# Float32 products of x itself, channel sums in four column groups, spread by GpSimd

**Trace summary.** The page is one execution under the profiler, slowest core; times in us unless marked ns, Lnnn a source line. Parts: engine busy times, 40 slices in busy tenths (PEclk is TensorE's granted clock), DMA queues, the critical chain, the costliest instruction groups (busy, mean ns, idle before and its releaser), DMA issues.

```text
span 128.0 us, 2213 instructions; the slowest of 8 cores (124.7 to 128.0 us)
## 1 busy us (share of the span) xinstructions
PE 114.3 (89%) x676; PEld 102.1 (80%) x676; DVE 108.1 (84%) x267; ACT 102.1 (80%) x171; POOL 98.5 (77%) x58
## 2 busy tenths in 40 slices
PE   4997998997899899989999999999998999998930
PEld 4775674786899799879898989998997979997720
DVE  1225965999969999999999999999999988889990
ACT  4219879999859999999999989999899999644400
POOL 5000079999749999999999998999999899996000
PEclk9999999999679999999999999999999999999995
DMA  3989999999810946991085564388919409599996
GB/s 89 232 261 308 337 326 341 301 364 332 313 46 0 183 186 119 207 343 73 0 161 205 109 147 189 122 161 167 344 73 177 192 0 187 113 284 251 354 409 254
DMA packets 6699, 26.42 MB, mean 206 GB/s; under 512 B 800, under 2 KB 800, under 8 KB 6688
## 3 DMA queue, kind: packets, MB, share of 16 engines
q1 hardware_dynamic: 5040, 19.79, 43.6%
q0 software_dynamic: 1648, 6.50, 26.6%
HBM read 10.36 MB, written 9.44 MB: 155 GB/s over the span
## 4 chain that ended last, share of the span: by engine, by line
DVE 43%; PE 21%; issue 12%; DMA 10%; ACT 8%; SPq 2%; DVEq 0%; ACTq 0%
DVE z_ps L717 16%; DVE x_sb L725 11%; PE z_ps L588 10%; DMA x_sb<-x 10%; PE s_ps L567 9%; DVE s_sb L647 6%; DVE y_sb L717 4%; ACT act_junk L405 3%; ACT x_hi L389 3%; ACT s_sb L427 2%; PE s_ps L558 2%; SPq L349 1%; DVE beta L697 1%; DVE mean_w L679 1%; DVE stat_ps L689 1%
## 5 line engine op out<-in xcount | busy, mean ns | idle before, releaser
L468 POOL TENSOR_TENSOR x_lo<-x_sb,x_hi 128x1152 fp32r<-128x1152 f32 x29 | 79.8, 2833 | 3.0 <-PE z_ps L588 2.5
L427 ACT ACTIVATE s_sb<-s_ps,s_bias,inv_var 128x1152 f32<-128x1152 f32 x26 | 34.1, 1310 | 8.2 <-PE s_ps L567 3.4
L717 DVE SCALAR_TENSOR_TENSOR z_ps<-z_ps,beta,s_sb 128x576 f32<-128x576 f32 x42 | 34.4, 819 | 2.1 <-PE z_ps L588 1.0
L405 ACT ACTIVATE act_junk<-x_sb 128x1152 bf16<-128x1152 f32 x30 | 34.6, 1155 | 0.7 <-DMA x_sb<-x 0.7
L725 DVE TENSOR_TENSOR x_sb<-z_ps,x_sb 128x576 f32<-128x576 f32 x42 | 31.8, 756 | 0.8
L588 PE MATMUL z_ps<-x_hi,wt_hi 128*128 128x288 f32 x116 | 27.6, 320 | 3.9 <-DVE x_sb L725 3.0
L588 PEld LDWEIGHTS z_ps<-x_hi,wt_hi 128*128 128x128 f32 x116 | 19.2, 190 | 8.0 <-DVE x_sb L725 6.6
L588 PE MATMUL z_ps<-x_lo,wt_hi 128*128 128x288 f32 x116 | 25.1, 298 | 0.0
L588 PE MATMUL z_ps<-x_hi,wt_lo 128*128 128x288 f32 x116 | 25.0, 297 | 0.0
L567 PE MATMUL s_ps<-x_hi,ones 128*128 128x384 f32 x87 | 22.0, 362 | 1.4 <-DVE s_sb L647 0.9
L567 PE MATMUL s_ps<-x_lo,ones 128*128 128x384 f32 x87 | 20.2, 340 | 0.0
(11 more groups left out here) (61 smaller groups left out, 111.5 us busy)
## 6 DMA issues: line engine op xcount, KB each, us to landing
x_sb<-x SPq DMA_DIRECT2D x16, 576.0 KB, 17.0
out<-x_sb SPq DMA_DIRECT2D x15, 576.0 KB, 3.2
x_sb<-y_sb POOLq DMA_DIRECT2D x11, 576.0 KB, 5.2
w_in<-w SPq DMA_DIRECT2D x2, 448.0 KB, 9.1
out<-x_sb SPq DMA_DIRECT2D x2, 288.0 KB, 3.0
b_in<-b POOLq DMA_DIRECT2D x2, 3.5 KB, 8.0
```

The lines of the kernel that those rows point to most:

```text
L405: nc.scalar.activation(act_junk[:, n % 2], x_sb[:, g], ACT.Square, accum_out=to).then_inc(squared, 1)
L427: nc.scalar.activation(thirds(s_sb[:, p % S_RING]), s_ps[:, :, 0:S_COLS], ACT.Identity, scale=inv_var[:, column:column + 1], bias=s_bias[: ...
L468: nc.gpsimd.tensor_tensor(lo_of(p), x_sb[:, g], hi_of(layer, g).bitcast(F32), ALU.subtract).then_inc(lo_ready, 1)
L717: nc.vector.scalar_tensor_tensor(out=to, in0=z, scalar=beta[:, column:column + 1], in1=unit_of(s_sb[:, p % S_RING], a), op0=ALU.add, op1=A ...
```

**Timings so far.**

| what | value |
|---|---|
| time, median of 3 runs | 129.27 us (128.76 to 130.03) |
| time of the profiled execution | 129.75 us |
| its span on the slowest core | 128.0 us |
| TensorE matmul, busy | 114.3 us (89%) |
| VectorE, busy | 108.1 us (84%) |
| ScalarE, busy | 102.1 us (80%) |
| GpSimd, busy | 98.5 us (77%) |
| chain that ended last, by engine | VectorE 43%, TensorE 21%, issue 12%, DMA 10%, ScalarE 8% |
| VectorE accumulator reads, x24 | 3.4 us |
| VectorE busy in 0 to 14 us | 5.03 us |
| VectorE busy in 50 to 80 us | 28.98 us; TensorE 28.68, ScalarE 29.25, GpSimd 29.42 us |
| granted TensorE clock, mean of a core | 0.977 to 0.99 |

**Task.**

```python
def _L0_conv_ref(x, offsets, tumor_center, kernel_w, kernel_b):
    ...
    kern = jnp.einsum('bchw,fc->bfhw', x, kernel_w) + kernel_b[None, :, None, None]
    kern = kern.reshape(B, O, K, H, W)
    out = jnp.einsum('bchw,bokhw->bohw', x, kern)
    return out
...
def _gn(v, G=32, eps=1e-5):
    B_, H_, W_, C_ = v.shape
    g = v.reshape(B_, H_, W_, G, C_ // G)
    m = jnp.mean(g, axis=(1, 2, 4), keepdims=True)
    s = jnp.var(g, axis=(1, 2, 4), keepdims=True)
    return ((g - m) / jnp.sqrt(s + eps)).reshape(v.shape)
...
x = x + _L0_conv_ref(_gn(x), L0_conv_offsets, L0_conv_tumor_center, L0_conv_kernel_w, L0_conv_kernel_b)
x = x + _L1_conv_ref(_gn(x), L1_conv_offsets, L1_conv_tumor_center, L1_conv_kernel_w, L1_conv_kernel_b)
```

**Modification.**

- x_hi, x_lo and the split of W are gone. Every product multiplies x_sb by wt in float32.
- The channel sum uses a matrix of 32 columns. Four matmuls of 288 columns each write to their own 32 partitions of one PSUM bank, so that each quarter of the pixels lies in its own 32 partitions.
- ScalarE copies this 128x288 tile to s_rows, with the sum of x as its accumulated output, and later scales it there. GpSimd's partition_broadcast spreads each quarter to all partitions of s_wide, four calls per job.
- s_wide has three buffers, z_ps three instead of two, y_sb four instead of three.
- Two more groups are added by DMA (13 instead of 11), and the jobs come in another order and in 13 batches instead of 12. The accumulated outputs of the multiply are gone.

```diff
-ORDER = "00001011000101011010010010111111"
-
-CHAIN_SIZES = (1, 2, 3, 3, 2, 4, 5, 1, 2, 3, 2, 4)
-
-NATIVE = ((0, 0), (0, 1), (0, 2))
-ADD_BY_DMA = (0, 1, 2, 3, 4, 5, 7, 8, 9, 10, 11)
...
-S_ON_DVE = (2, 3, 6, 8, 12, 13)
...
+ORDER = "00010011000101001110100010111111"
+
+CHAIN_SIZES = (1, 2, 2, 3, 3, 3, 3, 4, 3, 3, 2, 2, 1)
+
+ADD_BY_DMA = (0, 1, 2, 3, 4, 5, 6, 7, 8, 9, 10, 11, 12)
...
-HI_RING = (5, 4)
-LO_RING = 4
-S_RING = 2
-Y_RING = 3
+ROW_RING = 12
+S_RING = 3
+Y_RING = 4
+Z_RING = 3
...
+            def keep_rows(p):
+
+                layer, g = jobs[p]
+                column = plan.column[layer, g]
+                act.wait_ge(rows_summed, p + 1)
+                wait(act, s_spread, ROWS * (p + 1 - ROW_RING))
+                nc.scalar.activation(s_rows[:, p % ROW_RING], rows_ps[:, 0:ROW], ACT.Copy,
+                                     accum_out=x_sums[:, 0, column:column + 1]).then_inc(rows_kept, 1)
...
+            def scale_rows(p):
+
+                column = plan.column[jobs[p]]
+                wait_step(act, plan.chain_of[jobs[p]], "bias of s")
+                wait_rows_kept(act, p)
+                nc.scalar.activation(s_rows[:, p % ROW_RING], s_rows[:, p % ROW_RING], ACT.Identity,
                                      scale=inv_var[:, column:column + 1],
-                                     bias=s_bias[:, column:column + 1]).then_inc(s_ready, 1)
...
+                                     bias=s_bias[:, column:column + 1]).then_inc(rows_scaled, 1)
...
+            def spread(p, a):
+
+                if (p, a) == (0, 0):
+                    pool.wait_ge(ident_ready, 2)
+                if a == 0:
+                    pool.wait_ge(rows_scaled, p + 1)
+                    wait(pool, y_ready, UNITS * (p + 1 - S_RING))
+                for j in range(ROWS // UNITS * a, ROWS // UNITS * (a + 1)):
+                    row = slice(QUADRANT * j, QUADRANT * (j + 1))
+                    nc.gpsimd.partition_broadcast(s_wide[:, p % S_RING, ROW * j:ROW * (j + 1)],
+                                                  s_rows[row, p % ROW_RING], channels=C).then_inc(s_spread, 1)
...
             def channel_sums(p):
...
+                wait_x(pe, p)
+                for j in range(ROWS):
+                    mm = nc.tensor.matmul(rows_ps[QUADRANT * j:QUADRANT * (j + 1), 0:ROW], summing[:],
+                                          x_sb[:, jobs[p][1], ROW * j:ROW * (j + 1)], start=True, stop=True)
+                mm.then_inc(rows_summed, 1)
...
+                wait_x(pe, p)
+                pe.wait_ge(wt_ready, layer + 1)
+                for k in range(Z_BANKS):
+                    mm = nc.tensor.matmul(z_of(p, a)[:, k], wt[:, layer], unit_of(x_sb[:, g], a)[:, k], start=True,
+                                          stop=True)
                 mm.then_inc(prod_ready, 1)
...
             def multiply(p, a):
...
-                    wait_s(dve, p)
+                dve.wait_ge(s_spread, ROWS * p + ROWS // UNITS * (a + 1))
                 dve.wait_ge(prod_ready, UNITS * p + a + 1)
-                z = to = z_ps[:, a, :, 0:Z_COLS]
+                z = to = z_of(p, a)
...
-                to_sum = y_sum[:, a, g:g + 1] if layer == 0 and g not in SUM1_FROM_HI else None
                 nc.vector.scalar_tensor_tensor(out=to, in0=z, scalar=beta[:, column:column + 1],
-                                               in1=unit_of(s_sb[:, p % S_RING], a), op0=ALU.add, op1=ALU.mult,
-                                               accum_out=to_sum).then_inc(y_ready, 1)
+                                               in1=unit_of(s_wide[:, p % S_RING], a), op0=ALU.add,
+                                               op1=ALU.mult).then_inc(y_ready, 1)
```

More of the change, by code:

```diff
@@ L48 @@
[L48 to L60, removed]
[11 rows of a table removed]
@@ new lines @@
+CHAIN_SIZES = (1, 2, 2, 3, 3, 3, 3, 4, 3, 3, 2, 2, 1)
+ADD_BY_DMA = (0, 1, 2, 3, 4, 5, 6, 7, 8, 9, 10, 11, 12)
+SQUARE0_ON_DVE = (0, 1)
+ROWS_PLACES = (-0.95, 0.1, 0.2, 2.2, 2.3, 2.4, 2.6, 4.1, 4.2, 4.35, 7.05, 7.2, 7.35, 8.05, 10.15, 10.3, 10.5,
+    13.05, 13.2, 13.4, 16.05, 16.25, 16.4, 18.05, 23.05, 23.15, 23.2, 24.05, 26.05, 26.15, 27.05, 29.05)
+SQUARE_PLACES = (None, None, 0.15, 2.35, 0.3, 2.15, 2.45, 4.15, 2.25, 7.15, 2.55, 7.25, 4.25, 7.4, 7.1, 10.05,
+    10.2, 10.45, 13.1, 10.1, 16.1, 13.35, 13.25, 10.35, 16.3, 16.15, 20.05, 23.1, 23.3, 26.1, 26.25, 28.05)
@@ new lines @@
+MEAN_SQUARE_PLACES = (-0.9, 0.25, 2.5, 4.3, 7.3, 10.25, 13.15, 16.2, 20.1, 23.25, 26.2, 28.1, 30.05)
+ROOT_PLACES = (-0.85, 2.1, 4.05, 4.4, 7.45, 10.4, 13.3, 16.35, 20.15, 23.35, 26.3, 28.15, 30.1)
+W_ACT_PLACES = {("weights", 0): 0.05, ("weights", 1): 2.05}
+S_PLACES = (-0.9, -0.75, 0.05, 3.05, 4.05, 5.05, 6.1, 8.05, 8.1, 9.1, 10.05, 12.05, 13.1, 15.05, 18.05, 19.1,
+    21.05, 23.05, 24.1, 26.05, 28.05, 30.05, 32.05, 33.05, 40.05, 42.05, 43.05, 47.05, 48.05, 49.05, 51.05, 57.05)
+STAT_PLACES = (-0.85, 1.05, 6.05, 9.05, 13.05, 19.05, 24.05, 30.1, 36.05, 44.05, 49.1, 55.05, 58.05)
@@ new lines @@
+W_PE_PLACES = {("warm up", 0): -0.95, ("turn", 0): -0.8, ("rows", 0): -0.7, ("turn", 1): 1.1}
+STEP_PLACES = ((-0.9, -0.85, -0.8, -0.75, -0.55, -0.45, -0.4, -0.35, -0.3),
[12 rows of a table added]
+OTHER_DVE_PLACES = {("square", 0): -0.95, ("biases", 0): -0.7, ("square", 1): -0.65, ("rows", 0): -0.6, ("biases",
+    1): -0.5}
+ADD_PLACES = {0: 8.05, 1: 15.05, 2: 21.05, 3: 27.05, 4: 31.05, 5: 46.05, 6: 38.05, 7: 46.1, 8: 43.05, 9: 52.05,
+    10: 56.05, 11: 56.1, 12: 58.05}
+STORE_ORDER = (0, 1, 2, 3, 4, 6, 8, 5, 7, 9, 10, 11, 13, 12, 14)
@@ L84 @@
 W1_AFTER = 2
-HI_RING = (5, 4)
-LO_RING = 4
-S_RING = 2
-Y_RING = 3
+ROW_RING = 12
+S_RING = 3
+Y_RING = 4
+Z_RING = 3
 ROW_AT = 48
-S_BANKS = 3
+QUADRANT = 32
 Z_BANKS = 2
@@ L119, in __init__ @@
         self.first_of_1 = self.chain_of[1, 0]
[L122 to L133, removed]
+        act = dict(W_ACT_PLACES)
+        for p, job in enumerate(self.jobs):
+            act["rows", p] = ROWS_PLACES[p]
+            if not self.squared_by_dve(job):
+                act["square", p] = SQUARE_PLACES[p]
         for n in range(len(CHAIN_SIZES)):
             act["squared mean", n], act["root", n] = MEAN_SQUARE_PLACES[n], ROOT_PLACES[n]
-        pool.update({("add", g): at for g, at in ADD_PLACES.items()})
         pe = dict(W_PE_PLACES)
@@ L144, in __init__, with squared_by_dve @@
         self.dve = self.by_place(dve, 2 * UNITS * len(self.jobs))
-        self.pool = self.by_place(pool, len(self.jobs))
+        self.pool = self.by_place({("add", g): at for g, at in ADD_PLACES.items()}, UNITS * len(self.jobs))
         self.turn_at = self.sums_after_turn()
+    @staticmethod
+    def squared_by_dve(job):
+        return job[0] == 0 and job[1] in SQUARE0_ON_DVE
     @staticmethod
@@ L175, in build @@
     COUNT = C * N
-    S_COLS = N // S_BANKS
     UNIT = N // UNITS
     Z_COLS = UNIT // Z_BANKS
+    ROWS = C // QUADRANT
+    ROW = N // ROWS
     plan = Plan(GROUPS)
     jobs, slot, batches = plan.jobs, plan.slot, plan.batches
-    assert UNITS == 2 and max(S_COLS, Z_COLS) <= 512 and S_COLS * S_BANKS == Z_COLS * Z_BANKS * UNITS == N
+    turn_at = plan.turn_at
+    assert ROWS % UNITS == 0 and max(ROW, Z_COLS) <= 512 and ROW * ROWS == Z_COLS * Z_BANKS * UNITS == N
     ctx = ExitStack()
@@ L191, in build @@
         x_sb = sb("x_sb", [C, GROUPS, N])
[L192 to L195, removed]
+        s_rows = sb("s_rows", [C, ROW_RING, ROW])
+        s_wide = sb("s_wide", [C, S_RING, N])
+        y_sb = sb("y_sb", [C, Y_RING, N])
         act_junk = sb("act_junk", [C, 2, N], BF16)
-        sum_junk = sb("sum_junk", [C, max(1, len(NATIVE)), N], BF16)
         dve_junk = sb("dve_junk", [C, max(1, len(SQUARE0_ON_DVE)), N], BF16)
-        x_sums = sb("x_sums", [C, 2, GROUPS])
-        y_sum = sb("y_sum", [C, UNITS, GROUPS])
-        x1_sums = sb("x1_sums", [C, 2, GROUPS])
+        x_sums = sb("x_sums", [C, 2, len(jobs)])
         squared_mean = sb("squared_mean", [C, len(jobs)])
@@ L216, in build @@
         wt = sb("wt", [C, LAYERS, C])
-        wt_hi = sb("wt_hi", [C, LAYERS, C], F32R)
-        wt_lo = sb("wt_lo", [C, LAYERS, C], F32R)
-        ones = sb("ones", [C, 512], F32R)
+        warm = sb("warm", [C, 512], F32R)
+        summing = sb("summing", [C, QUADRANT])
         averaging = sb("averaging", [C, C])
         ident = sb("ident", [C, C])
-        s_ps = ctx.enter_context(nc.psum_tensor("s_ps", [C, S_BANKS, 512], F32))
-        z_ps = ctx.enter_context(nc.psum_tensor("z_ps", [C, UNITS, Z_BANKS, 512], F32))
+        z_ps = ctx.enter_context(nc.psum_tensor("z_ps", [C, Z_RING, Z_BANKS, 512], F32))
+        rows_ps = ctx.enter_context(nc.psum_tensor("rows_ps", [C, 512], F32))
         stat_ps = ctx.enter_context(nc.psum_tensor("stat_ps", [C, 512], F32))
-        turned = (z_ps[:, 0, 0, 0:C], s_ps[:, S_BANKS - 1, S_COLS:S_COLS + C])
-        row_ps = (z_ps[:, 1, 0, 0:1], stat_ps[:, ROW_AT:ROW_AT + 1])
+        turned = (z_ps[:, Z_RING - 1, 0, 0:C], rows_ps[:, ROW:ROW + C])
```

(188 more changed lines are left out.)

72 lines of the change are left out of this document (4 added, 68 removed), and 23 rows, old and new, of the table STEP_PLACES.

**Outcome.** The edit cost 6.6% of the run time.

The changed kernel took 138.09 us (137.92 to 138.14, 4 runs), the kernel before 129.56 us in the same job: a ratio of 1.066, 95% interval 1.060 to 1.072. It is slower; the forecast was 117 us, between 110 and 137.

A forecast was written before the change was run, and what follows sets the result against it. VectorE and TensorE were taken to share the job pace once x has arrived. VectorE's saving off the whole time, 129.3 - 14.4 = 114.9 us, with 2 us given back, made 117 us, range 110 to 137 us.

The forecast's parts named there:

- the give-back: Whole kernel: 2 us given back for s passing ScalarE then GpSimd before the multiply, and DMA adds crowding the stores.
- VectorE's saving: VectorE: 14.4 us less busy time, from dropped scalings of s, accumulator reads and adds, less a thirteenth chain of small steps.
- The strongest reason for a slower kernel: GpSimd: a broadcast takes 1 us, 4.4 us per job with issue of adds, about 150 us; slower overall 0.20.
- 0.3 to 0.7 us: GpSimd: length of one 288-column broadcast, 1.3 to 2.8 us per job, inside VectorE's pace.
- the sign: Whole kernel: faster by over 1% at 0.74, within 1% at 0.06, slower by over 1% at 0.20.
- 93.7 us busy: VectorE: busy time left after taking 14.4 us off 108.1 us.
- the term of the accumulator reads: VectorE: dropping the accumulator reads saves 3.4 us, as in the table.
- 2.4 us per job: TensorE: sums and products together if column groups work side by side; 3.9 us in turn, instead of 2.75 us.
- the term that the forecast took at 3 in 4: TensorE: eight sum records cost about 0.5 us with column groups side by side, chance 3 in 4; 1.9 us in turn.
- the products: TensorE: eight float32 product records cost 1.9 us per job instead of 1.6 us.
- Two more were counted as 3.0 us less: VectorE: adds of two more groups leave it for DMA, 4 x 0.76 = 3.0 us.

The follow-up runs named there:

- one load: Kernel of one library with the standard library loaded after GpSimd's last work, so each execution loads once: 130.55 us, ratio 1.004 to the kernel before.

**Why the prediction was wrong.**

The main cause of the slowdown is the start, and there the loading of GpSimd's code. The changed program loads code twice, once ahead of the affine_select that makes the identity matrix, with 14.87 us of idle time, and once ahead of the first partition_broadcast, with 9.96 us. With only that undone, by one line that makes a single library serve both operations, the kernel took 121.2 us instead of 138.1 us, and 0.932 (0.926 to 0.938) of the time before instead of 1.066. Everything else of the change was still in it. A second, smaller cost is two late DMA adds at the end, 2.8 us.

Point by point:

- **The step that failed** was the give-back: the prediction took VectorE's saving, 14.4 us, off the whole time and allowed 2 us for the longer way of s through ScalarE and GpSimd and for the DMA adds. It took the start to be as before, without giving a reason. Measured, the first multiply moved from 14.04 to 29.04 us: 14.87 us of GpSimd waiting for code ahead of affine_select, where the kernel before has the same pair and a gap of 0.25 us, and 9.96 us ahead of the first broadcast. In the kernel before the identity was ready at 3.3 us and held nothing up, so no wait in its trace pointed there, and the forecast priced a broadcast only while it runs, not what has to be in place before the first one.
- **What a load costs depends on the library that the last execution left.** When the kernel before was made to load the other library after its last work on GpSimd, nothing else changed, its affine_select started at 17.31 us instead of 3.05 and it took 139.0 us (a single run) instead of 130.1. When the one-library kernel was made to do the same the other way round, it took 130.6 us instead of 121.2. In the traces the wait is put down to "issue" ahead of the operation; on the slowest core of the four runs that show it, it was 9.46 to 14.87 us long. Meanwhile x was being loaded, in the changed kernel at a mean of 222 GB/s in 0 to 14 us and of 331 GB/s in 14 to 30 us.
- **The strongest reason for a slower kernel was named wrongly.** The prediction named GpSimd's broadcasts, at 1 us each, which would give 150 us. A broadcast takes 0.60 us, inside the 0.3 to 0.7 us that had been worked out from GpSimd's copy and subtraction, and four of them with the DMA issue fit inside a job: from 80 to 110 us GpSimd was busy for 24.88 of 30 us. GpSimd did turn the sign, but by loading code, not by running it.
- **VectorE.** The forecast was 93.7 us busy, measured 96.1 us: 12.0 us less than before and not 14.4. Most of the miss lies in the term of the accumulator reads, taken off at their own length, 24 of them at 0.14 us, 3.4 us. VectorE's timeline of the kernel before, 86 to 91 us, first a unit without a read and then one with it:

```profile
86.17 0.82 DVE L717 SCALAR_TENSOR_TENSOR z_ps<-z_ps,beta,s_sb 128x576 f32<-128x576 f32 x1
87.03 0.76 DVE L725 TENSOR_TENSOR x_sb<-z_ps,x_sb 128x576 f32<-128x576 f32 x1
87.70 0.82 DVE L717 SCALAR_TENSOR_TENSOR z_ps<-z_ps,beta,s_sb 128x576 f32<-128x576 f32 x1
88.43 0.14 DVE L717 DVE_READ_ACCUMULATOR z_ps<-z_ps,beta,s_sb 128x1 f32 x1
88.61 0.76 DVE L725 TENSOR_TENSOR x_sb<-z_ps,x_sb 128x576 f32<-128x576 f32 x1
```

The read begins before the multiply ends. The add starts 0.91 us after its multiply with a read between them and 0.86 us after it without, so the 24 reads were worth about 1.2 us and not 3.4, an estimate from these rows. The 32 jobs took 99.1 us from the first multiply to the end of the last add instead of 111.0, a gain of 11.8 us. VectorE was busy for 90.9 us of that stretch instead of 103.1: its saving did reach the jobs whole. That 11.8 us is near the 14.4 - 2 = 12.4 us forecast for the whole kernel is partly luck, since the saving was smaller and the give-back fell outside the jobs.
- **TensorE.** The forecast was 2.4 us per job if the column groups work side by side. Measured were 0.62 us for the sums and 2.14 us for the products, 2.76 us together, beside 2.75 us before. No row of the kernel before shows the sums at 0.5 us, the term that the forecast took at 3 in 4 for column groups side by side; the changed kernel shows 0.62 us. So the choice came true; the products were sized too small, at 1.9 us. In the trace of the changed kernel four records in four column groups, each 0.43 us long, take 0.45 us together, and eight of them 0.62 us of the chain, against 2.14 us for eight of the same length in the full width, 3.5 times as long. At 2.76 us per job TensorE was busy without a gap from 80 to 110 us, beside VectorE with 29.33 of 30 us, and the chain from 60 to 100 us is TensorE's alone. Whether cheaper products would have made the jobs faster wasn't tested.
- **The DMA adds.** Two more were counted as 3.0 us less on VectorE and part of a 2 us give-back. The stretch from the last add to the end grew from 3.0 to 7.8 us; with two of the thirteen put back on VectorE it was 2.5 us, and the kernel took 135.3 us instead of 138.1. The last two stores then landed 2.1 us after their issue instead of 5.2. The jobs took 2.0 us more and the end 5.3 us less, so these two adds cost more at the end than they save in the middle.

With one library the kernel took 121.2 us against the forecast of 117, so the give-back of 2 us was too small even without the loads. Its first multiply started at 14.70 us, 0.7 us later than before, its 32 jobs took 97.2 us and its end 7.6 us, 4.6 us longer than before. One library and eleven adds together weren't run.

**What to carry to other kernels.**

Before an operation that GpSimd has not run so far is brought in, ask which code library it lies in, whether the rest of the program's GpSimd work lies in the same, and what the last execution leaves there. One library for the whole program made this change worth 7% instead of costing 7% (0.932 and 1.066 of the time before). And what a late DMA add saves on VectorE has to be weighed against the stretch after the last add. Here the last of thirteen was issued 9.8 us before VectorE's last add ended, and 7.8 us followed; the last of eleven was issued 17.3 us before it, and 2.5 us followed.

**What the runs showed of the hardware.**

- A load of GpSimd code shows in these views as a pair of MODIFY_POOL_CONFIG, 1 to 115 ns long, in its queue and as idle time put down to "issue": 14.87 us and 9.96 us in the changed kernel, 13.97 us with one load, 14.38 us in the kernel before with the other library left behind. In the kernel before, which leaves no other library behind, the whole gap ahead of affine_select is 0.25 us, and affine_select starts within 0.1 us of the pair. With one library asked for by hand and none other left behind it is 0.16 us.
- What GpSimd has loaded outlasts an execution: a load of another library after the last work of one made the start of the next slower, by 8.8 us of the kernel's time in one run of the kernel before and by 9.3 us in the kernel of one library.
- Less clock was granted after the waits: after 9.3 us without a matmul TensorE was granted 0.72 in 14 to 30 us. After two more gaps of 2.0 and 2.1 us between 27 and 34 us it was granted 0.83 in 30 to 50 us. It was 1.00 in both stretches when the loads were gone.
- Float32 matmuls with 32 weight columns in four column groups ran side by side: eight records of 288 columns took 0.62 us, against 2.14 us for eight with 128 weight columns.
- On VectorE the read of an accumulator, 0.14 us long, put the add behind it off by 0.05 us only (0.91 against 0.86 us from the start of the multiply).
